# A lookup-and-interaction tower on one core: one transfer of the results, another order at the first lookup, and gathers that no longer wait for TensorE

## The chip, the cores and the metric

The kernel runs on one core of a Trainium2 chip. The metric is the time of one execution on the device in microseconds (us), as the median of several runs. Engines are named as the profile names them: PE (TensorE), PEld (TensorE's weight loads), DVE (VectorE), ACT (ScalarE), POOL (GpSimd) and SP (SyncE, which here only issues transfers). PEq, ACTq and SPq are their queues.

## The reference, cut to what matters

The batch has B = 512 rows. Each row looks up 27 embeddings of 128 numbers. One table has 125000 rows, eight have 12500, twelve have 1250 and six have 1000. Then all pairs of embeddings are multiplied, and a small network with one output follows. All of it is float32.

```python
e = jnp.stack([tbl_f[ids[:, f]] for f in range(27)], axis=1)      # 512 x 27 x 128
z = jnp.einsum('bnd,bmd->bnm', e, e)[:, i, j]                     # the 351 pairs i < j
h = jnp.concatenate([z, dense_ctx], axis=1)                       # 351 + 16
h = jnp.maximum(h @ W_top1 + b_top1, 0.0)                         # 512 x 512
h = jnp.maximum(h @ W_top2 + b_top2, 0.0)                         # 512 x 256
y = h @ W_top3                                                    # 512 x 1
```

## The kernel before, in words

The batch is cut into T = 4 tiles of 128 rows. The embeddings come in two ways.

**Picks.** The twelve smallest tables are read whole, and PE looks the rows up by a product with a one-hot matrix. The first six have 8 chunks of 128 rows, the other six 10. For pick k, SP loads the ids (copied to all partitions) and the table. ACT rounds the table to its high part (lines 580 to 583, `split_high`), and DVE makes the low part (line 508, `split_low`). The one-hot pieces `hot` are made by both: DVE compares ids with row numbers (line 501, `make_hot`; for the first pick also lines 487 and 490, `first_hot`, in halves of the batch), and ACT makes the last two or three chunks by a distance (line 591, `make_last_hot`) and a Relu over all of them (line 598, `finish_last_hot`). PE then multiplies each chunk twice, with the high part and the low part (line 363), and ACT copies the result out of PSUM (line 571, `pick_copy`). `hot` and `parts` have two buffers each, so DVE and ACT wait for the semaphore `picked` of two picks before, which PE raises with the last product of a pick.

**Gathers.** The other fifteen tables, and for the first tile two more, are gathered by POOL with indirect transfers, one for each table and tile: 62 in all (line 320). They go into a ring of ten slots of four features (a "quad"). PE transposes each quad (line 338) and ACT or DVE copies it to `ET` (lines 566 and 481). POOL waits for `filled`, the transposes, only where it would overwrite a slot. In the kernel before it also waits at 19 places for the progress of PE, by three lists of gather numbers: `BEHIND_PICKS` (twelve gathers, each behind a pick), `BEHIND_UNITS` (five, each behind a product unit) and `BEHIND_LAYERS` (two, behind a layer of tile 0). The gathers 44 and 45 wait for units 0 and 1.

**Products.** With `ET` of a tile complete, PE multiplies the features of each pair of rows with themselves. That is two "units" for each tile, eight in all, each of 64 very small products of 54 columns (line 382). After each half of a unit PE raises `multiplied`, and DVE and ACT copy the half to `gram` (lines 516 and 605). SP and ACT write `gram` to DRAM (line 186), and it is read back transposed (line 200) for layer 1 (lines 394 and 409), layer 2 (line 426) and layer 3 (lines 442 and 444).

The order of the work on PE, ACT and DVE is a list written by hand (`steps`, lines 243 to 249): the first ten picks with the transposes of the quads 0 to 8 between them, then units 0 and 1, pick 10, quad 9, pick 11, quads 10 and 11, units 2 and 3, the network of tile 0, and so on to tile 3, whose network ends the program.

**Results.** For tiles 0 to 2 layer 3 gives a column of 128 results (line 442: `h2` is the stationary operand and one column moves), which DVE copies to `y_cols`. For tile 3 it gives a row (line 444), copied to `y_sb`. SP writes the columns to `out` first (line 289), the row when it is ready (line 291), and waits for both.

```python
if number in BEHIND_PICKS:
    pool.wait_ge(picked, BEHIND_PICKS.index(number) + 1)
if number in BEHIND_UNITS:
    pool.wait_ge(multiplied[H - 1], 2 * (BEHIND_UNITS.index(number) + 1))
```

## Time and profile before

| | |
|---|---|
| median of 3 runs | 129.48 us (128.91 to 129.59) |
| the profiled execution | 128.64 us, of which the span on the core is 126.0 us |
| mean granted clock of TensorE | 0.973 of full speed |
| busy share: PE, PEld, DVE, ACT, POOL | 84%, 71%, 59%, 55%, 51% |
| TensorE instructions | 994 products, 994 weight loads |
| POOL's gathers | 62, of 0.99 us on average |

The time of an execution is its span and 2.6 us around it. A row of the timeline gives start and duration in us, the engine, the line, the operation with the tensor that it writes and the one that it reads, how many were merged (x16), and in brackets the idle time before it and what ended that. "remote" there, and "another core or an unknown queue" in the chain, is a wait for which the profile shows no releaser at that time; "issue" is time in which the engine waited for nothing that the profile shows. A row of stretches gives the stretch, its length, then for PE, PEld, DVE, ACT and POOL the busy time and the number of instructions in it, and last PE's granted clock (1.00 is full), the busy share of the DMA engines and GB/s.

### The profile page before, as it was taken

To read this page: it belongs to the slowest core of one execution; us is meant where nothing else is said; L and a number is where in the kernel's file an instruction comes from. 1 tells how busy PE (TensorE), PEld (TensorE's weight loads), DVE (VectorE), ACT (ScalarE), POOL (GpSimd) and SP (SyncE) were. 2 spreads that over 40 slices of the span, in tenths; PEclk is the share of its full clock that TensorE was granted. 3 is DMA by queue.
4 is the path that set the end of the run, shared out by engine and by line. 5 is a ranking of instruction groups with operands and counts; after the bars stand their busy time and mean duration, and the time that the engine had idled before them with its cause. 6 is when DMAs were issued, how large, how long until landed. Compare 5 with 4: busy or idle time off the path is not lost.

```text
span 126.0 us, 2437 instructions
## 1 busy us (share of the span) xinstructions
PE 105.3 (84%) x994; PEld 89.5 (71%) x994; DVE 73.9 (59%) x81; ACT 69.8 (55%) x100; POOL 63.8 (51%) x72
## 2 busy tenths in 40 slices
PE   5996998699999996699663999779969699997970
PEld 5974886388876783486452998767969598996950
DVE  2499994999999949997901791214304225522210
ACT  4069964999999929998970376205202241231110
POOL 2487783775878748783783387355745300004000
PEclk9999999859999999999999599999999999999999
DMA  2998987447777867194371145630542133033100
GB/s 58 241 381 213 294 258 230 133 119 293 270 170 275 256 175 263 44 197 181 72 282 43 29 162 98 213 65 22 182 101 44 47 140 55 7 121 76 7 0 0
DMA packets 13463, 18.32 MB, mean 145 GB/s; under 512 B 8017, under 2 KB 8863, under 8 KB 13452
## 3 DMA queue, kind: packets, MB, share of 16 engines
q1 hardware_dynamic: 9952, 12.90, 33.7%
q0 software_dynamic: 2048, 4.13, 12.0%
q10 hardware_dynamic: 1452, 1.14, 2.8%
q8 instruction: 8, 0.13, 0.6%
q14 instruction: 3, 0.02, 0.1%
HBM read 16.39 MB, written 1.77 MB: 144 GB/s over the span
## 4 chain that ended last, share of the span: by engine, by line
PE 44%; ACT 26%; issue 12%; DMA 8%; another core or an unknown queue 4%; SPq 1%; DVE 1%; ACTq 0%
PE psG L382 15%; PE psG L363 11%; ACT hot L591 9%; ACT parts L583 6%; PE psG L409 5%; ACT hot L598 5%; DMA table<-in_tbl 4%; PE psH L426 4%; PE psT L338 3%; PE psH L363 3%; ACT ET L566 2%; DMA pair_grams<-gram 2%; PE psH L394 2%; ACT ET L571 2%
## 5 line engine op out<-in xcount | busy, mean ns | idle before, releaser
L320 POOL DMA_INDIRECT rows<-in_tbl,ids_sb x62 | 61.5, 991 | 35.9 <-issue 16.5
L363 PE MATMUL psG<-hot,parts 128*128 128x512 f32 (+1 forms) x196 | 50.0, 405 | 5.8 <-issue 2.4
L363 PEld LDWEIGHTS psG<-hot,parts 128*128 128x128 f32 x196 | 36.3, 194 | 16.4 <-issue 8.3
L501 DVE TENSOR_TENSOR hot<-pick_ids,psH 128x1536 fp32r<-128x1536 int32 (+2 forms) x23 | 40.6, 1802 | 4.5 <-remote 4.5
L382 PE MATMUL psG<-ET 128*54 128x54 f32 x512 | 18.6, 226 | 8.6 <-issue 8.2
L382 PEld LDWEIGHTS psG<-ET 128*54 128x54 f32 x512 | 16.3, 140 | 10.9 <-issue 10.3
L591 ACT ACTIVATE hot<-pick_ids,row_no 128x512 fp32r<-128x512 int32 (+1 forms) x30 | 19.2, 703 | 0.6 <-ACT gram L605 0.6
L605 ACT COPY gram<-psG 128x432 f32<-128x432 f32 x8 | 7.3, 912 | 21.5 <-PE psG L382 21.5
L508 DVE TENSOR_TENSOR parts<-table,parts 128x512 fp32r<-128x512 f32 (+1 forms) x24 | 17.1, 752 | 0.0
L516 DVE COPY gram<-psG 128x432 f32<-128x432 f32 x8 | 7.2, 902 | 15.6 <-remote 11.7
L598 ACT ACTIVATE hot<-hot 128x1024 fp32r<-128x1024 f32 (+2 forms) x12 | 14.7, 1223 | 0.3
L583 ACT CAST parts<-table 128x1280 fp32r<-128x1280 f32 (+1 forms) x11 | 12.9, 1176 | 0.0
L571 ACT COPY ET<-psG 128x512 f32<-128x512 f32 (+1 forms) x11 | 6.9, 631 | 8.8 <-remote 5.7
L338 PE MATMUL psT<-ident,rows 128*128 128x128 f32 x62 | 9.3, 273 | 0.0
L200 POOL DMA_DIRECT2D zT<-pair_grams x2 | 1.4, 727 | 15.3 <-DMA pair_grams<-gram 15.3
L566 ACT COPY ET<-psT 128x512 f32<-128x512 f32 (+2 forms) x13 | 7.4, 571 | 2.6 <-PE psT L338 2.0
L338 PEld LDWEIGHTS psT<-ident,rows 128*128 128x128 f32 x62 | 7.5, 140 | 1.2
L426 PE MATMUL psH<-h,w_sb 128*128 128x128 f32 x64 | 8.2, 278 | 0.0
L426 PEld LDWEIGHTS psH<-h,w_sb 128*128 128x128 f32 x64 | 7.6, 191 | 0.2 <-ACT h L620 0.2
L449 PE MATMUL psH<-ident 128*128 128x128 f32 x28 | 6.2, 422 | 1.5 <-POOL ident L298 1.5
L449 PEld LDWEIGHTS psH<-ident 128*128 128x128 f32 x28 | 6.0, 331 | 1.5 <-POOL ident L298 1.5
L531 DVE TENSOR_SCALAR h<-psH,b_sb 128x128 f32<-128x128 f32 x7 | 2.2, 347 | 7.9 <-PE psH L426 4.7
(34 smaller groups left out, 51.1 us busy)
## 6 DMA issues: line engine op xcount, KB each, us to landing
table<-in_tbl SPq DMA_DIRECT2D x6, 640.0 KB
table<-in_tbl SPq DMA_DIRECT2D x6, 512.0 KB
pick_ids<-in_picked_ids SPq DMA_DIRECT2D x11, 256.0 KB
rows<-in_tbl,ids_sb POOLq DMA_INDIRECT x62
pair_grams<-gram SPq DMA_DIRECT2D x4, 216.0 KB, 2.2
pair_grams<-gram ACTq DMA_DIRECT2D x4, 216.0 KB, 2.7
w_sb<-in_w SPq DMA_DIRECT2D x1, 768.0 KB
w_sb<-in_w SPq DMA_DIRECT2D x1, 512.0 KB
```

Of the source, the lines that this page charges most:

```text
L320: pool.indirect_dma_start(out=rows[:, n % RING, x, :], out_offset=None, in_=gathered_tables[f], in_offset=bass.IndirectOffsetOnAxis(ap=ids ...
L338: last = pe.transpose(psT[:, n % 2, x, :], rows[:, n % RING, x, :], ident[:, :])
L363: last = pe.matmul(picked_psum(k), parts[:, k % 2, x, c, :], hot[:, k % 2, c, looked_up(k)], start=x == 0 and c == 0, stop=x == 1 and c == ...
L382: last = pe.matmul(psG[R * h:R * h + S * F, m % 2, bank, S * F * x:S * F * (x + 1)], group, group, start=True, stop=True)
L426: last = pe.matmul(h2_psum(t, n), w2_sb[:, k, P * n:P * (n + 1)], h1[:, k, :], start=k == first, stop=k == end)
L449: pe.matmul(psH[:, 0, 0, :], ident[:, :], ident[:, :], start=True, stop=True)
L501: dve.tensor_tensor(hot[:, k % 2, first:end, looked_up(k)], pick_ids[:, k % TABLES, looked_up(k)].unsqueeze(1).to_broadcast(shape), number ...
L508: dve.tensor_tensor(parts[:, k % 2, 1, first:end, :], table[:, k % TABLES, first:end, :], parts[:, k % 2, 0, first:end, :], ALU.subtract). ...
L566: act.copy(*quad_views(n)).then_inc(et_act, 1)
L583: act.copy(parts[:, k % 2, 0, 0:CH[k], :], table[:, k % TABLES, 0:CH[k], :]).then_inc(high_ready, 1)
L591: act.activation(hot[:, k % 2, c, looked_up(k)], pick_ids[:, k % TABLES, looked_up(k)], ACT.Abs, bias=row_number(k, c), scale=-1.0).then_i ...
L598: act.activation(last, last, ACT.Relu, bias=1.0, scale=-1.0).then_inc(last_hot_ready, 1)
```

## The change

It has five parts.

1. All 512 results are rows: layer 3 has the weights as the stationary operand for every tile, DVE copies each row into one line `y_sb` of 512 numbers, and SP writes it with one transfer at the end.
2. First lookup: the ids of pick 0 come in one transfer on ACT's queue (before: one half on ACT's, one on SP's). DVE makes its pieces for the whole batch at once. ACT makes three pieces of that lookup (before two), and two of them stand before it splits the table.
3. The ids of the gathers lie in the order in which POOL takes them (62 columns, before 68).
4. POOL's 19 waits for PE's progress are taken out. The waits for free slots of the ring stay.
5. The transposes of quad 15 stand before layer 2 of tile 1 (before: behind it).

```diff
-    BY_ACT = [2 if chunks == min(CH) else 3 for chunks in CH]
+    BY_ACT = [2 if chunks == min(CH) and k > 0 else 3 for k, chunks in enumerate(CH)]
-    BEHIND_PICKS = [8, 11, 14, 17, 21, 24, 29, 33, 37, 42, 48, 51]
-    BEHIND_UNITS = [44, 45, 53, 54, 60]
-    BEHIND_LAYERS = [57, 59]
...
-        ids_sb = sb("ids_sb", [P, T, FG + LATE], i32)
+        ids_sb = sb("ids_sb", [P, T * FG + LATE], i32)
...
-        y_sb = table[0:1, 0, 0, 0:P]
-        y_cols = sb("y_cols", [P, T - 1])
+        y_sb = table[0:1, 0, 0:B // D, :].rearrange("o a d -> o (a d)")
...
-        steps += quads(13, 14) + [("layer1", 1)] + quads(14, 15) + [("layer2", 1), ("layer2_end", 1)]
-        steps += quads(15, 17) + [("layer3", 1)] + units(3) + [("write", 3)]
+        steps += quads(13, 14) + [("layer1", 1)] + quads(14, 16) + [("layer2", 1), ("layer2_end", 1)]
+        steps += quads(16, 17) + [("layer3", 1)] + units(3) + [("write", 3)]
...
-                if k == 0:
-                    sp.dma_start(pick_ids[:, 0, B // 2:B], picked_ids[0, B // 2:B].partition_broadcast(V)).then_inc(pick_ids_in[0], 16)
-                else:
+                if k > 0:
...
-            sp.wait_ge(y_ready, T - 1)
-            sp.dma_start(out[0:B - P, :].rearrange("(t p) o -> p (t o)", p=P), y_cols[:, :], allow_slow_non_contiguous=True).then_inc(out_done, 16)
             sp.wait_ge(y_ready, T)
-            sp.dma_start(out[B - P:B, :].rearrange("p o -> o p"), y_sb).then_inc(out_done, 16)
-            sp.wait_ge(out_done, 32)
+            sp.dma_start(out.rearrange("b o -> o b"), y_sb[:, :]).then_inc(out_done, 16)
+            sp.wait_ge(out_done, 16)
...
                 for x, f in enumerate(fs):
-                    if number in BEHIND_PICKS:
-                        pool.wait_ge(picked, BEHIND_PICKS.index(number) + 1)
-                    if number in BEHIND_UNITS:
-                        pool.wait_ge(multiplied[H - 1], 2 * (BEHIND_UNITS.index(number) + 1))
-                    if number == BEHIND_LAYERS[0]:
-                        pool.wait_ge(l1_done, N1)
-                    if number == BEHIND_LAYERS[1]:
-                        pool.wait_ge(l2_done, N2)
                     pool.indirect_dma_start(
                         out=rows[:, n % RING, x, :], out_offset=None, in_=gathered_tables[f],
-                        in_offset=bass.IndirectOffsetOnAxis(ap=ids_sb[:, t, f:f + 1], axis=0),
+                        in_offset=bass.IndirectOffsetOnAxis(ap=ids_sb[:, number:number + 1], axis=0),
...
-                    if t < T - 1:
-                        last = pe.matmul(y_psum(t), h2[:, k, :], w3_sb[:, k:k + 1], start=k == 0, stop=k == N2 - 1)
-                    else:
-                        last = pe.matmul(y_psum(t), w3_sb[:, k:k + 1], h2[:, k, :], start=k == 0, stop=k == N2 - 1)
+                    last = pe.matmul(y_psum(t), w3_sb[:, k:k + 1], h2[:, k, :], start=k == 0, stop=k == N2 - 1)
...
-            def first_hot():
...
+            act.dma_start(pick_ids[:, 0, :], picked_ids[0].partition_broadcast(V)).then_inc(pick_ids_in[0], 16)
...
+            make_last_hot(0, 0, 2)
             split_high(0)
-            make_last_hot(0)
+            make_last_hot(0, 2)
             finish_last_hot(0)
```

ACT's queue at the first lookup, before. `parts` is the split table, `hot` the one-hot pieces.

```order
L626 DMA pick_ids<-in_picked_ids 128x256
L580 CAST parts<-table 128x512 [waits table_in_0,row_no_ready]
L581 CAST parts<-table 128x512
L591 ACTIVATE hot<-pick_ids,row_no 128x512 [waits pick_ids_in_0,first_ids_in]
L591 ACTIVATE hot<-pick_ids,row_no 128x512
```

The same place now.

```order
L589 DMA pick_ids<-in_picked_ids 128x512
L554 ACTIVATE hot<-pick_ids,row_no 128x512 [waits pick_ids_in_0,row_no_ready]
L554 ACTIVATE hot<-pick_ids,row_no 128x512
L546 CAST parts<-table 128x512 [waits table_in_0]
L547 CAST parts<-table 128x512
L554 ACTIVATE hot<-pick_ids,row_no 128x512 [waits pick_ids_in_0]
L561 ACTIVATE hot<-hot 128x1536 [waits distance_ready]
```

Two distances now stand ahead of the split of the table, one behind it, and the Relu that follows covers three pieces.

POOL's queue before, from gather 44 on: each row is a gather (or a few).

```order
L320 DMA rows<-in_tbl,ids_sb 128x128 [waits multiplied_1,filled]
L320 DMA rows<-in_tbl,ids_sb 128x128 [waits multiplied_1]
L320 DMA rows<-in_tbl,ids_sb 128x128
L320 DMA rows<-in_tbl,ids_sb 128x128 [waits filled]
L320 DMA rows<-in_tbl,ids_sb 128x128 [waits picked]
L320 DMA rows<-in_tbl,ids_sb 128x128 x2
L320 DMA rows<-in_tbl,ids_sb 128x128 [waits picked,filled]
```

POOL's queue now, from the first gather on.

```order
L302 DMA rows<-in_tbl,ids_sb 128x128 [waits ids_in,row_int_ready]
L302 DMA rows<-in_tbl,ids_sb 128x128 x35
L302 DMA rows<-in_tbl,ids_sb 128x128 [waits filled]
L302 DMA rows<-in_tbl,ids_sb 128x128 x3
L302 DMA rows<-in_tbl,ids_sb 128x128 [waits filled]
```

The gathers are the same and in the same order; 36 of them stand in a row without any wait but the first, and after that only `filled` is waited for.

## Rows read from the trace of the kernel before

**Rows 1.** The page, part 4: shares of the chain that ended last

```profile
PE 44%; ACT 26%; issue 12%; DMA 8%; another core or an unknown queue 4%; SPq 1%; DVE 1%; ACTq 0%
```

**Rows 2.** Stretches: units 0 and 1 (three rows), 2 and 3, 4, 5, 6 and 7

```profile
62.90:64.30 1.40, 1.32 (x45) 1.22 (x45) 0.17 (x1) 1.40 (x3) 1.09 (x2) 1.00 0.88 347
64.30:68.80 4.50, 1.44 (x16) 0.82 (x17) 0.00 (x0) 1.10 (x1) 2.72 (x3) 1.00 0.36 121
68.80:72.10 3.30, 3.29 (x68) 3.20 (x68) 2.23 (x3) 0.91 (x1) 0.94 (x1) 0.52 0.09 26
81.60:87.00 5.40, 4.26 (x129) 3.77 (x129) 1.41 (x3) 1.36 (x2) 2.83 (x3) 1.00 0.21 45
92.40:95.50 3.10, 2.00 (x66) 1.92 (x65) 1.11 (x3) 0.00 (x0) 1.18 (x2) 1.00 0.39 78
96.00:100.00 4.00, 2.86 (x66) 2.33 (x66) 0.42 (x2) 0.90 (x1) 1.95 (x3) 1.00 0.19 51
106.80:110.20 3.40, 3.38 (x129) 3.33 (x129) 1.55 (x3) 0.92 (x1) 0.00 (x0) 1.00 0.11 18
```

**Rows 3.** Timeline of POOL: gathers 28, 43, 44 and the last

```profile
43.93 1.28 POOL L320 DMA_INDIRECT rows<-in_tbl,ids_sb  x1 [0.30 <-issue]
...
66.69 0.94 POOL L320 DMA_INDIRECT rows<-in_tbl,ids_sb  x1 [0.30 <-issue]
69.94 0.94 POOL L320 DMA_INDIRECT rows<-in_tbl,ids_sb  x1 [2.31 <-PE psG L382]
...
98.08 0.94 POOL L320 DMA_INDIRECT rows<-in_tbl,ids_sb  x1 [0.30 <-issue]
```

**Rows 4.** Timeline around the end of pick 6: PE, ACT

```profile
42.39 0.60 PE L338 MATMUL psT<-ident,rows 128*128 128x128 f32 x4
...
46.86 0.66 ACT L571 COPY ET<-psG 128x512 f32<-128x512 f32 x1 [2.44 <-remote]
```

**Rows 5.** Source line 320, POOL's gathers, and what ended the idle time before

```profile
L320 POOL DMA_INDIRECT rows<-in_tbl,ids_sb x62: 938/944/1403, 4.7 to 98.1; - x62
  issue: 16.5, 51
  remote: 7.4, 4
  PE psG L382: 7.0, 5
  PE psT L338: 2.0, 1
```

**Rows 6.** Timeline of PE at the end of unit 5

```profile
98.13 0.34 PE L382 MATMUL psG<-ET 128*54 128x54 f32 x5 [0.38 <-issue]
98.86 0.39 PE L382 MATMUL psG<-ET 128*54 128x54 f32 x6 [0.39 <-issue]
99.62 0.29 PE L382 MATMUL psG<-ET 128*54 128x54 f32 x2 [0.37 <-issue]
```

**Rows 7.** Timeline of the first lookup: SP, DVE, ACT

```profile
1.23 0.41 SPq L261 DMA_DIRECT2D pick_ids<-in_picked_ids  x1
5.85 0.95 DVE L490 TENSOR_TENSOR hot<-pick_ids,psH 128x768 fp32r<-128x768 int32 x1 [0.85 <-DMA pick_ids<-in_picked_ids]
7.32 0.62 ACT L580 CAST parts<-table 128x512 fp32r<-128x512 f32 x1 [4.53 <-DMA table<-in_tbl]
8.37 1.33 ACT L591 ACTIVATE hot<-pick_ids,row_no 128x512 fp32r<-128x512 int32 x2
9.73 1.06 ACT L598 ACTIVATE hot<-hot 128x1024 fp32r<-128x1024 f32 x1
```

**Rows 8.** Waits of SP's queue for transfers

```profile
SPq L200 <- DMA pair_grams<-gram: 4.5, 2, 2.3
SPq L85 <- DMA out_y<-table: 2.8, 1, 2.8
```

**Rows 9.** DMA queues in the stretch from 108 to 109 us

```profile
q8 instruction: 1, 0.02, 8.2%
```

More of the change, by code:

```diff
@@ L497, in make_hot @@
                 own = CH[k] - BY_ACT[k]
-                for first, end in ((0, HOT_SPLIT), (HOT_SPLIT, own))[k == 0:]:
+                for first, end in ((0, HOT_SPLIT), (HOT_SPLIT, own)):
                     shape = [V, end - first, how_many(k)]
@@ L583, in split_high, with make_last_hot @@
                     act.copy(parts[:, k % 2, 0, 0:CH[k], :], table[:, k % TABLES, 0:CH[k], :]).then_inc(high_ready, 1)
[L585 to L588 removed]
+            def make_last_hot(k, first=0, end=None):
                 act.wait_ge(pick_ids_in[k], 16)
[L590 removed]
+                for c in range(CH[k] - BY_ACT[k], CH[k])[first:end]:
                     act.activation(hot[:, k % 2, c, looked_up(k)], pick_ids[:, k % TABLES, looked_up(k)], ACT.Abs, bias=row_number(k, c),
@@ L718 @@
         "in_dense": np.ascontiguousarray(np.asarray(inputs["dense_ctx"]).T),
-        "in_ids": np.ascontiguousarray(ids[:, gathered].reshape(-1, 128, len(gathered)).transpose(1, 0, 2)),
+        "in_ids": np.ascontiguousarray(np.concatenate([ids[:128, gathered]] + [ids[b:b + 128, gather] for b in range(128, len(ids), 128)], 1)),
         "in_picked_ids": np.ascontiguousarray(ids[:, pick].T),
```

24 lines of the change are left out of this document (3 added, 21 removed).

## The prediction

> **What bounds the kernel.** I read the chain of waits first, then the stretches, and POOL's timeline. The chain's largest owners are PE with 44% and ACT with 26%, and 12% is "issue", time for which no wait is shown [rows 1]. The stretches show where PE has such time, the 512 short products of the units, and what goes with it [rows 2]. Units 6 and 7 (128 products) take 3.4 us, and POOL does nothing. Every other pair of units has gathers beside it and is longer. Units 0 and 1 take 9.2 us from 62.9 to 72.1: 45 products in the first 1.4 us, then 16 in 4.5 us, then the rest at 0.52 of the clock, once PE has idled. Units 2 and 3 take 5.4 us, unit 4 3.1 and unit 5 some 3.9, where two of them take 3.4 when POOL is still. And the slow stretch of unit 0 ends, at 68.8, 1.2 us after gather 43 has ended at 67.63; the next gather waits for the unit and starts at 69.94 [rows 3]. So while gathers are issued one behind the other, PE gets through some 50 of these short products and then only a few at a time.
>
> The picks show the same in another form [rows 4]. The transposes behind pick 6 start at 42.39, so its last product is out by then, but ACT, which waits for `picked`, goes on at 46.86 only, idle for 2.44 us without a named releaser. POOL's gather 28 ends at 45.21 [rows 3] and the next one waits for the same semaphore; the release comes 1.6 us after. What PE reports arrives late while gathers run, and soon after they stop. I have no direct row for the mechanism; that GpSimd's stream holds up TensorE is my reading of seven such places.
>
> **The change part by part.** The sum is made against the profiled execution of 128.64 us; the median of the runs is 0.84 us above, and I add the difference to that median.
>
> *POOL's waits out.* A gather takes 0.94 us with 0.30 us of "issue" before it [rows 5]. Ten times POOL waited for something else, 7.4 + 7.0 + 2.0 = 16.4 us, and once longer on "issue" (16.5 us for 51, so 1.2 us more than 51 times 0.30). Without them each still has its 0.30, so 16.4 - 3.0 + 0.9 = 14.3 us go. The ring does not hold POOL: the slots of the last seven quads are those of the quads 0 to 6, transposed among the picks. So the last gather ends not at 99.0 but at 84.7 us, and from the first one to there POOL has no pause. Nobody waits for gathers on the chain, so their being earlier gives nothing by itself.
>
> What is collided with counts. Units 4 and 5 and most of 2 and 3 come to lie behind the last gather, and take what units 6 and 7 take: 5.3 - 3.4 = 1.9, 3.1 - 1.7 = 1.4 and 3.9 - 1.7 = 2.2, together -5.5 us. Units 0 and 1, though, now run wholly beside gathers. After the 45 products up to 64.25, 83 are left. The price of each is open, for no row shows more than 4.5 us of such a stretch. Bounds: 16 in 4.5 us (3.5 for each us, [rows 2]), and unit 5's 11 products from 98.13 to 99.62 (7.4, [rows 6]). I take both together, 27 in 6.0 us, 4.5 for each us, since the first row is the same place and the second shows it without w1's transfer. 83 / 4.5 = 18.4 us, to 82.7 instead of 72.15: +10.5 us. At 7.4 it is +3.3. At 3.5 the gathers end first (84.7 + 1.1, then the rest at full rate), about +13.9.
>
> *First lookup.* SP issues one transfer less ahead of the first table, which is 0.41 us and the gap [rows 7], so the table is in perhaps 0.45 us sooner, if the fuller transfer of ids does not take the bandwidth. ACT's work from table to finished pieces was two casts, two distances (1.24) and a Relu (1.06), 3.4 us. Now it is two casts (1.14), one distance (0.62) and a Relu over three (1.06 x 1.4, so 1.49): 0.2 less. The two distances ahead start with the ids, by 5.85 at the latest, and end by 7.1. That makes ACT -0.4 (0 to -0.7). DVE had done half of its first piece before 5.85 and starts later with one chunk less to do, 0.3 us later in the worst case. Since DVE and ACT share the pace of the picks, I put -0.2 (bounds -0.7 and +0.3). PE's `half_hot` wait goes with it.
>
> *One transfer of results.* The columns' transfer ran beside layer 1 of tile 3, and its completion is in SP's last wait: 2.8 us, where `gram`'s two writes took 2.25 each [rows 8]. If the many 4-byte writes held it up, the single one needs 2.25: -0.5; I take that, bounds 0 and -0.9. The Trainium skill's page "DMA: Bandwidth & Descriptors", section "Queues, rings and completion order", says a completion increment lands only after every earlier write of that DMA engine; by it the gain would be there, and the trace's 2.8 against 2.25 agrees.
>
> *With one answer: nothing.* Layer 3 in rows has as many products as before. DVE's row copies are 0.1 us longer than columns and have the reads of `gram` or units to hide behind. Ids in order change 62 columns for 68 in a transfer that is done before POOL starts. Quad 15 ahead of layer 2 leaves PE's sum as it was; its copy by ACT comes sooner, but unit 6 waits for quad 16, on DVE.
>
> Sum: +10.5 - 5.5 - 0.2 - 0.5 = **+4.3 us**, so 132.9 us against the profiled 128.64, and against the median 129.48 **133.8 us**.
>
> **The rivals.** A change of 0.5% (0.65 us) is about what a measurement of this kernel can tell from none.
>
> *PE recovers beside the gathers: faster.* If the few at a time turn out nearer 7.4 for each us, or stop by themselves, units 0 and 1 cost +3.3 or nothing and the rest is gain: 129.48 + 3.3 - 6.2 = 126.6, or 123.3. It decides at 83 products in 14.6 us, 5.7 for each us, between my two rows, which is why it has a large chance. For it: in the first 1.4 us of unit 0 PE ran at full rate though POOL was busy for 1.09 of them [rows 2]. Against: in each of the four slow places the slowness lasted until after a gather ended. The Trainium skill's page "DMA: Bandwidth & Descriptors", section "Rules for kernel authors", advises to issue a DMA early and wait for it late; by it the waits should go, and the result would be on this side. The stretches speak against that rule here.
>
> *The stalls are PE's own: no difference.* If its instruction supply were short, they would stay where they are, and only start and end count: -0.7, 128.8. Against: one instruction block is fetched within 108 to 109 us [rows 9], while units 6 and 7 run without a gap. The Trainium skill's page "Runtime: NRT & Kernel Launch", section "Instruction fetch mechanics", says such a refill is mostly hidden, and this row agrees. In this case the change would do little of what it says.
>
> *The picks suffer as well: slower still.* POOL's three pauses in the picks were each followed by the release of `picked`, 1.5 to 1.6 us after. Without pauses `picked` may stay out longer, and ACT and DVE stand. One such place cost 2.4 us [rows 4]; three more of them give 133.8 + 2.4 to 7.2, so 136 to 141.
>
> **How the numbers follow.** My case, units 0 and 1 stretched, has 0.43, with a range of its own from 130 to 137 (rates 5.2 and 3.5). The picks too: 0.17. Recovery: 0.33. PE's own stalls: 0.07, on the edge of 0.5%. So faster 0.34, same 0.06, slower 0.60. The range for 8 in 10 goes from 124.5, which leaves out the best end of the recovery, to 138.5, which leaves out the worst of the picks. It is wide because its middle, 127 to 130, is the least likely part.
>
> **What would show it.** Gathers without a pause and the last one ending near 85. Units 0 and 1 with some 45 quick products, then groups of about five with "issue" before each, until past 80; no DVE or ACT copy of `gram` before that. Units 2 to 5 at 1.7 us each. The first Relu of ACT ending near 10.4, not 10.8. SP's last wait at about 2.2. I am wrong if units 0 and 1 take under 15 us with POOL busy beside them, or if units 4 and 5 still have gaps when no gather runs.

## The result and the profile after

The changed kernel takes **150.09 us** (median of 10 runs, 149.05 to 150.85). The kernel before, run beside it, takes 129.08 us (127.55 to 129.59). The ratio is 1.167, 95% interval 1.162 to 1.173, so it is slower by 21 us. The prediction had the direction right (133.8 us, slower with 0.60), but the time lies far above its range, which ended at 138.5. The profiled execution took 150.12 us with a span of 148.2, against 128.64 and 126.0. Executions in which TensorE's clock was disturbed are left out of all ratios in this document; the medians count every execution, and the traces of e8, e12 and e18 are of such executions.

The page of the changed kernel shows where the time went before any query: the 40 slices of 3.7 us (digits are tenths of busy time).

```profile
PE   5979970972120000079999799979999999999794
...
DVE  2599909300000000599969999678714343254211
ACT  4589705600000000399968999997834214313110
POOL 2378777777777771178766787100000000000300
PEclk9999998576555555557999999999999999999999
```

From slice 9 to slice 16 DVE and ACT stand, in the middle of the picks. PE is busy for one or two tenths of the slices 10 to 12 and not at all from 13 to 17. The only engine that works is POOL. The shares of the chain, which answer to [rows 1], give the name of that time:

```profile
PE 32%; another core or an unknown queue 28%; ACT 23%; DMA 9%; issue 5%; SPq 1%; DVE 0%; ACTq 0%
```

It was 4% before. The same chain in order of time shows that it is nearly one piece (start, length in us, what):

```profile
17.57 4.68 another core or an unknown queue
...
28.28 32.51 another core or an unknown queue
...
98.64 3.41 PE psG L362 x128
```

For 32.5 us ACT waits for a semaphore that nobody visible raises. The timeline of ACT has the instruction, the copy of a finished pick out of PSUM, which waits for `picked`; it answers to the 2.44 us of [rows 4]. Counted along ACT's queue it is the copy of pick 2 (the copies of the picks 0 and 1 start at 13.67 and 22.27):

```profile
60.81 0.61 ACT L537 COPY ET<-psG 128x512 f32<-128x512 f32 x1 [32.53 <-remote]
```

PE's timeline up to there. L343 are the products of the picks, L320 the transposes. The first row is pick 2 with its 16 products, the second the transposes of quad 1; pick 3 starts at 26.06:

```profile
16.61 3.88 PE L343 MATMUL psG<-hot,parts 128*128 128x512 f32 x16
20.49 0.66 PE L320 MATMUL psT<-ident,rows 128*128 128x128 f32 x4
26.06 5.89 PE L343 MATMUL psG<-hot,parts 128*128 128x512 f32 x14 [4.91 <-DVE hot L468]
32.10 0.39 PE L343 MATMUL psG<-hot,parts 128*128 128x512 f32 x1 [0.16 <-issue]
34.20 0.39 PE L343 MATMUL psG<-hot,parts 128*128 128x512 f32 x1 [1.71 <-issue]
36.30 0.37 PE L320 MATMUL psT<-ident,rows 128*128 128x128 f32 x1 [1.71 <-issue]
37.70 0.47 PE L320 MATMUL psT<-ident,rows 128*128 128x128 f32 x1 [1.03 <-issue]
41.20 0.37 PE L320 MATMUL psT<-ident,rows 128*128 128x128 f32 x1 [3.02 <-issue]
43.30 0.37 PE L320 MATMUL psT<-ident,rows 128*128 128x128 f32 x1 [1.73 <-issue]
63.87 6.24 PE L343 MATMUL psG<-hot,parts 128*128 128x512 f32 x16 [20.19 <-ACT parts L549]
```

Pick 2 is through PE at 20.5, yet ACT learns of it at 60.81, 40 us later. Pick 3 is through at 34.6, with the last instructions one by one and up to 3 us of "issue" before each; pick 4 then needs what ACT has not copied and split yet. When the wait ended is seen against POOL's timeline (gathers 39, 40 and the last), which answers to [rows 3]:

```profile
55.26 0.94 POOL L302 DMA_INDIRECT rows<-in_tbl,ids_sb  x1 [0.30 <-issue]
62.47 0.94 POOL L302 DMA_INDIRECT rows<-in_tbl,ids_sb  x1 [6.27 <-remote]
...
91.75 1.28 POOL L302 DMA_INDIRECT rows<-in_tbl,ids_sb  x1 [0.31 <-issue]
```

Forty gathers stream from 5.71 us without a pause. Then the ring stops POOL at 56.20. The slot that it wants was freed by the transposes of quad 1, which PE had done at 21.15, but POOL does not see that before 62.47: their semaphore is as late as the one for ACT. 4.6 us after POOL stops, ACT is released. The last gather ends at 93.03.

The same trace limits what this shows. From 62.47 to 93.03 POOL issues the other 22 gathers, most at the same distance, with one pause of 1.45 us (six of them take 1.13 to 1.46 us; of those between 27.80 and 56.20 none takes over 0.95). Beside them PE does the picks 4 to 9 and ACT copies each 0.6 to 4.1 us after its last product starts. And the copy of pick 1 came at 22.27, 5.9 us after that pick was through, without any stop of POOL. So gathers without a rest do not always hold TensorE up until they stop, and what starts the long hold-up near 20 us is not shown.

Behind the gathers all is as clean as units 6 and 7 were in [rows 2] (units 0 and 1, 2 and 3, 4, 5):

```profile
98.64 3.41 PE L362 MATMUL psG<-ET 128*54 128x54 f32 x128 [0.95 <-issue]
110.75 3.41 PE L362 MATMUL psG<-ET 128*54 128x54 f32 x128
119.55 1.81 PE L362 MATMUL psG<-ET 128*54 128x54 f32 x64
121.82 1.81 PE L362 MATMUL psG<-ET 128*54 128x54 f32 x64
```

The ten picks and nine quads ahead of unit 0 end with these transposes, before (first row) and now:

```profile
61.22 0.49 PE L338 MATMUL psT<-ident,rows 128*128 128x128 f32 x3
97.20 0.49 PE L320 MATMUL psT<-ident,rows 128*128 128x128 f32 x3
```

The accounts by stage: PE is through with them at 97.7 instead of 61.7, +36.0 us. What follows takes 50.5 us instead of 64.3, -13.8. Together +22.2, the difference of the spans.

At the first lookup, answering to [rows 7], ACT:

```profile
5.25 1.33 ACT L554 ACTIVATE hot<-pick_ids,row_no 128x512 fp32r<-128x512 int32 x2 [2.46 <-DMA pick_ids<-in_picked_ids]
...
8.43 1.49 ACT L561 ACTIVATE hot<-hot 128x1536 fp32r<-128x1536 f32 x1
```

The Relu ends at 9.9, not 10.8. At the end SP's last wait, which answers to [rows 8], is 0.9 instead of 2.8 us:

```profile
SPq L82 <- DMA out_y<-table: 0.9, 1, 0.9
```

### The profile page after: what moved, and what is told of

It is laid out like the page before. It is cut to its first block, busy times and chain, and to the rows that moved or that the text cites. A ratio compares the mean times of both kernels' runs of the same rounds, so it can differ in the third digit from the quotient of the medians.

```text
span 148.2 us, 2431 instructions
## 1 busy us (share of the span) xinstructions
PE 105.0 (71%) x994; PEld 87.8 (59%) x994; DVE 73.8 (50%) x80; ACT 71.5 (48%) x101; POOL 63.9 (43%) x72
## 4 chain that ended last, share of the span: by engine, by line
PE 32%; another core or an unknown queue 28%; ACT 23%; DMA 9%; issue 5%; SPq 1%; DVE 0%; ACTq 0%
PE psG L362 9%; PE psG L343 8%; ACT hot L554 8%; ACT parts L549 6%; DMA table<-in_tbl 6%; ACT hot L561 4%; PE psH L406 4%; PE psG L389 4%; ACT ET L537 3%; PE psT L320 3%; PE psH L343 2%; DMA pair_grams<-gram 2%; PE psH L374 2%; DMA zT<-pair_grams 2%
## 5 line engine op out<-in xcount | busy, mean ns | idle before, releaser
L343 PE MATMUL psG<-hot,parts 128*128 128x512 f32 (+1 forms) x196 | 53.3, 423 | 29.7 <-ACT parts L549 20.2
L343 PEld LDWEIGHTS psG<-hot,parts 128*128 128x128 f32 x196 | 38.6, 206 | 42.2 <-issue 31.0
L468 DVE TENSOR_TENSOR hot<-pick_ids,psH 128x1536 fp32r<-128x1536 int32 (+3 forms) x24 | 41.8, 1780 | 43.6 <-remote 40.1
L554 ACT ACTIVATE hot<-pick_ids,row_no 128x512 fp32r<-128x512 int32 (+1 forms) x31 | 19.8, 698 | 3.1 <-DMA pick_ids<-in_picked_ids 2.5
L320 PE MATMUL psT<-ident,rows 128*128 128x128 f32 x62 | 10.3, 282 | 7.5 <-issue 7.5
L561 ACT ACTIVATE hot<-hot 128x1536 fp32r<-128x1536 f32 (+2 forms) x12 | 15.1, 1258 | 0.3
L362 PE MATMUL psG<-ET 128*54 128x54 f32 x512 | 13.9, 213 | 1.0 <-issue 0.9
L362 PEld LDWEIGHTS psG<-ET 128*54 128x54 f32 x512 | 13.2, 130 | 2.0 <-issue 1.3
L320 PEld LDWEIGHTS psT<-ident,rows 128*128 128x128 f32 x62 | 7.7, 143 | 9.0 <-issue 7.7
L389 PE MATMUL psG<-zT,w_sb 125*128 125x128 f32 (+1 forms) x48 | 6.2, 281 | 0.6 <-DMA zT<-pair_grams 0.4
```

Of the source, the lines that this page charges most:

```text
L320: last = pe.transpose(psT[:, n % 2, x, :], rows[:, n % RING, x, :], ident[:, :])
L343: last = pe.matmul(picked_psum(k), parts[:, k % 2, x, c, :], hot[:, k % 2, c, looked_up(k)], start=x == 0 and c == 0, stop=x == 1 and c == ...
L362: last = pe.matmul(psG[R * h:R * h + S * F, m % 2, bank, S * F * x:S * F * (x + 1)], group, group, start=True, stop=True)
L389: last = pe.matmul(h1_psum(t, n), w1_sb[0:ROWS[c], c, P * n:P * (n + 1)], zT[0:ROWS[c], t, c, :], start=c == 0, stop=c == NC - 1)
L468: dve.tensor_tensor(hot[:, k % 2, first:end, looked_up(k)], pick_ids[:, k % TABLES, looked_up(k)].unsqueeze(1).to_broadcast(shape), number ...
L554: act.activation(hot[:, k % 2, c, looked_up(k)], pick_ids[:, k % TABLES, looked_up(k)], ACT.Abs, bias=row_number(k, c), scale=-1.0).then_i ...
```

## The experiments

After the result the theory was A: a stream of gathers without a rest keeps the other engines from seeing TensorE's progress, in picks and units alike, until the stream stops. The rivals were that another part of the change did it, that POOL's load in general or the DMA traffic did it, and later what kind of rest is needed. All ratios below are against the kernel before, run on the same chip.

### Which part of the change

**Waits out alone (e1).** The kernel before without the waits for PE's progress, and nothing else changed.

```diff
-                    if number in BEHIND_PICKS:
-                        pool.wait_ge(picked, BEHIND_PICKS.index(number) + 1)
...
-                    if number == BEHIND_LAYERS[1]:
-                        pool.wait_ge(l2_done, N2)
```

> The kernel before with nothing changed but GpSimd's 19 waits taken out. Theory A (the waits are the whole loss: without a pause in its stream of gathers, GpSimd holds up what TensorE reports, until the ring stops the stream): 148 to 153 us, with one wait of ACT of 25 to 35 us for picked, and the last gather of the first stream (number 39 or 40) ending shortly before its release. Theory B (the new order at the first lookup, with its later gathers, sets the stall off): within 2% of 129 us here.

Measured: 150.91 us against 127.42, ratio 1.186 (1.178 to 1.195). The waits, by length (in total, times, longest):

```profile
DVE hot L493 <- remote: 36.8, 4, 30.8
ACT ET L563 <- remote: 36.2, 4, 29.8
```

As theory A expected. Taking out the waits alone gives the whole loss, with the same signature.

**All but the waits (e2).** The changed kernel with the three lists and the waits put back.

```diff
+                    if number in BEHIND_PICKS:
+                        pool.wait_ge(picked, BEHIND_PICKS.index(number) + 1)
...
```

> The changed kernel with the 19 waits put back: parts 1, 2, 3 and 5 of the change alone. Theory A: no long wait; the transfer of results gives 1.9 us (the last wait of SP 0.9 instead of 2.8), the first lookup 0 to 0.7, so 126.5 to 128 us. Theory B: over 140 us.

Measured: 126.54 us, ratio 0.994 (0.990 to 0.998). The other four parts together gain a little.

**One transfer alone (e3).** The kernel before with part 1 of the change: rows for every tile, one transfer.

```diff
-                    if t < T - 1:
-                        last = pe.matmul(y_psum(t), h2[:, k, :], w3_sb[:, k:k + 1], start=k == 0, stop=k == N2 - 1)
-                    else:
...
-            sp.dma_start(out[0:B - P, :].rearrange("(t p) o -> p (t o)", p=P), y_cols[:, :], allow_slow_non_contiguous=True).then_inc(out_done, 16)
...
+            sp.dma_start(out.rearrange("b o -> o b"), y_sb[:, :]).then_inc(out_done, 16)
```

> The kernel before with one transfer of results and nothing else. If the columns' 4-byte writes hold up the end: SP's last wait falls from 2.8 to about 0.9 us and the time by 1.5 to 2.2 us, to about 127.2. If the 2.8 us is the price of any last write here: no difference (under 0.3 us).

Measured: 126.08 us, ratio 0.988 (0.982 to 0.994), and SP's last wait is 0.9 us. This is the best kernel with all of the work in it.

**First lookup alone (e4).** The kernel before with part 2 of the change.

```diff
...
-            split_high(0)
-            make_last_hot(0)
+            make_last_hot(0, 0, 2)
+            split_high(0)
+            make_last_hot(0, 2)
```

> The kernel before with the new order at the first lookup and nothing else. By its own steps ACT's first Relu ends 0.8 us sooner (9.9 instead of 10.8) and pick 1 up to 0.4 us sooner; but the next wait for picked (until 20.7 in the kernel before) may take it back: -0.7 to +0.3 us, so 128.4 to 129.4.

Measured: 128.70 us, ratio 1.009 (1.005 to 1.013): a small loss of 1.1 us, outside the -0.7 to +0.3 that was expected. ACT's Relu ends at 9.7 us, where it ends at 10.3 in the kernel with only the one transfer, so the step did what it was to do. But PE's picks are 0.3 to 0.4 us later by 23 and 38 us (group starts 23.65 and 38.50 against 23.30 and 38.07). Why is not settled, and these 0.4 us are less than the loss.

### Picks or units, pauses or progress

**POOL's own pauses (e5).** The changed kernel; after every sixth gather up to 48 POOL clears a scratch of 128x2048 (1.83 us) and waits for that, not for PE.

```diff
+                    if number in (6, 12, 18, 24, 30, 36, 42, 48):
+                        pool.memset(scratch[:, :], 0.0).then_inc(rested, 1)
+                        pool.wait_ge(rested, number // 6)
```

> The changed kernel, still without any wait of GpSimd for TensorE, but with eight pauses of GpSimd's own making: after every sixth gather up to the 48th it fills a scratch tensor of 2048 columns and waits for that (about 2 us, an estimate from the 0.20 us for 128 columns, taken as mostly fixed). Theory C (any pause in the stream lets TensorE's reports through): no wait of ACT for picked over 8 us, and a time of 125 to 136 us, of which some is the pauses themselves. Theory D (it has to be a wait tied to TensorE's progress): the long wait stays, over 145 us.

Measured: 142.21 us against 129.67, ratio 1.095 (1.084 to 1.107). The time lies between the ranges of the theories C and D. The picks are free, unit 0 starts at 62.8 as before. The loss has moved to the units. Units 0 and 1, with a rest after each six gathers beside them, take 10.5 us (9.2 before). Units 2 and 3 take 21.9 us (83.4 to 105.3), with an ACT wait of 18.9; beside them run the gathers 48 to 61, which have no rest left between them. So POOL need not wait for PE's progress: a rest of another cause, after each six gathers, is enough for the picks.

**Plain transfers (e6).** The changed kernel with each gather replaced by a plain transfer of 128 rows from POOL's queue.

```diff
-                    pool.indirect_dma_start(
-                        out=rows[:, n % RING, x, :], out_offset=None, in_=gathered_tables[f],
-                        in_offset=bass.IndirectOffsetOnAxis(ap=ids_sb[:, number:number + 1], axis=0),
-                    ).then_inc(gathered[n], 16)
+                    pool.dma_start(rows[:, n % RING, x, :], gathered_tables[f][P * t:P * (t + 1), :]
+                                   ).then_inc(gathered[n], 16)
```

> The changed kernel with a plain transfer of 128 rows in the place of each gather, also issued by GpSimd, in the same number and size (64 KB) and with the same waits; the rows are the wrong ones. Theory E (any stream of transfers that GpSimd describes holds TensorE up): a long wait for picked again, over 140 us. Theory F (only the gathers, by their ids, do): no wait over 5 us, and under 130 us.

Measured: 108.32 us against 129.67, ratio 0.834 (0.827 to 0.842). The same bytes and the same queue, and no wait without a named releaser anywhere; TensorE's clock is full throughout. The transfers take 0.54 us each and POOL waits for the ring three times, 9.2 us in all; the last one is issued by 47.9. Units 0 and 1:

```profile
56.97 3.41 PE L360 MATMUL psG<-ET 128*54 128x54 f32 x128 [0.43 <-issue]
```

For the picks this rules out the DMA traffic and POOL's transfers as such. For the units it says nothing, since no transfer of POOL runs beside them here. It also shows a thing the profile of before hid: that kernel, too, gives away up to some 21 us to its gathers.

**Waits behind the picks only (e7).** The changed kernel with the twelve waits of `BEHIND_PICKS`, without those of units and layers.

```diff
+                    if number in BEHIND_PICKS:
+                        pool.wait_ge(picked, BEHIND_PICKS.index(number) + 1)
```

> The changed kernel with the twelve waits behind picks put back, and the seven behind units and layers left out. If the picks' waits are what keeps the kernel going: no wait of ACT for picked over 6 us. Units 0 and 1 then have gathers 42 to 47 beside them; by the prediction's sum they take longer than the 9.2 us of before, 12 to 18 us, and the time is 128 to 134 us. If the units' waits matter as much as the picks' do: over 140 us.

Measured: 142.09 us, ratio 1.094 (1.085 to 1.104), so the units' waits matter too. The picks are as before, and units 0 and 1 do what the prediction said, a quick start and then a few products at a time:

```profile
63.27 1.59 PE L365 MATMUL psG<-ET 128*54 128x54 f32 x48 [0.66 <-issue]
65.25 0.37 PE L365 MATMUL psG<-ET 128*54 128x54 f32 x6 [0.39 <-issue]
66.72 0.32 PE L365 MATMUL psG<-ET 128*54 128x54 f32 x4 [1.10 <-issue]
...
75.28 2.76 PE L365 MATMUL psG<-ET 128*54 128x54 f32 x53 [0.37 <-issue]
87.66 1.41 PE L365 MATMUL psG<-ET 128*54 128x54 f32 x48
```

Units 0 and 1 take 14.8 us. Units 2 and 3, which begin at 87.66, take 18.2, with gathers beside them to 101.4.

### What in the stream does it

**Every second gather a plain transfer (e9).**

```diff
+                    if number % 2 == 1:
+                        pool.dma_start(rows[:, n % RING, x, :], gathered_tables[f][P * t:P * (t + 1), :]
+                                       ).then_inc(gathered[n], 16)
+                    else:
```

> The changed kernel with every second gather replaced by a plain transfer of 128 rows of the same table on the same queue (so half the rows are the wrong ones and the output is not the reference's). The stream has no pause of POOL in it: an indirect gather of 0.94 us, 0.30 us, a plain one of 0.54 us, 0.30 us, and so on. Theory G1, any stream of transfers that POOL issues without a rest keeps TensorE's reports back once gathers are in it: ACT still waits over 15 us for the pick's semaphore and the time is 135 to 150 us. Theory G2, each gather holds TensorE up for its own sake and what stands between two gathers is enough of a pause if it is a plain transfer: no ACT wait in the picks over 3 us, and 108.3 (all plain) plus at most what the product units lose, so 110 to 122 us.

Measured: 108.19 us against 127.12, ratio 0.850 (0.841 to 0.859): G2, with a time below its range. The gathers go on to 67.9, one every 1.85 us. Units 0 and 1 start at 56.87 and take 3.41 us, so only two gathers fall beside them, one from 56.95 to 58.64 and the first of these:

```profile
59.50 0.98 POOL L306 DMA_INDIRECT rows<-in_tbl,ids_sb  x1 [0.30 <-issue]
60.48 0.56 POOL L303 DMA_DIRECT2D rows<-in_tbl  x1
61.35 0.99 POOL L306 DMA_INDIRECT rows<-in_tbl,ids_sb  x1 [0.30 <-issue]
```

**Half the rows (e11).** The changed kernel, each gather with 64 rows.

```diff
-                        out=rows[:, n % RING, x, :], out_offset=None, in_=gathered_tables[f],
+                        out=rows[0:P // 2, n % RING, x, :], out_offset=None, in_=gathered_tables[f],
...
```

> The changed kernel with gathers of 64 rows instead of 128 (the other half of each slot is zero, so the output is not the reference's; POOL clears that half once ahead of the first gather, some 4 us). If the hold-up goes by the number of gather instructions or by POOL being without a rest, it stays: ACT waits over 15 us for a pick's semaphore, 140 to 152 us. If it goes by the descriptors that the gathers write, half of them leave room: no wait over 5 us, 112 to 130 us. The duration of one gather (0.94 us with 128 rows) tells in addition whether POOL's time goes by rows.

Measured: 151.06 us, ratio 1.186 (1.174 to 1.199). ACT waits 32.6 us in one piece. A gather takes 0.907 instead of 0.944 us. So half the rows change nothing: it goes by the gather instructions and not by the bytes or rows that they move.

**A small plain transfer behind each quad, or behind every second gather (e12, e13).** All 62 gathers stay; 17 or 31 transfers of 16 bytes are added.

```diff
+                    if x == len(fs) - 1:
+                        pool.dma_start(spare[:, number, :], gathered_tables[0][0:1, 0:4]).then_inc(spare_in, 16)
```

> The changed kernel with one plain transfer of 16 bytes on POOL's queue behind the gathers of each quad (17 more instructions, into memory that nobody reads). Theory K, a plain transfer of POOL lets TensorE's reports out, whatever its size: no ACT wait over 3 us in the picks, the gathers end 17 x 0.84 = 14 us later than without, near 98 to 100, and since the last units stand near 89 in the kernel with all plain transfers, the time is 110 to 120 us. Theory L, it was the distance between gathers (2.1 instead of 1.24 us on average) and not the kind of the instruction between them: gathers in fours stay locked, an ACT wait over 10 us, 135 to 150 us.

Measured: 145.15 us against 129.24 (142.33 to 146.84 in four runs, so no interval): the time of theory L. The picks ahead of unit 0 are free (their last transposes end at 62.4). But units 0 and 1 take 22.8 us, to 85.7, with ACT waiting 20.6 us in one piece, and pick 10 behind them is late as well: its last product starts at 92.9 and its copy at 99.9, after the last gather.

```diff
+                    if number % 2 == 0:
+                        pool.dma_start(spare[:, number, :], gathered_tables[0][0:1, 0:4]).then_inc(spare_in, 16)
```

> As the one with a plain transfer of 16 bytes behind each quad, but behind every second gather (31 more). Theory K: no lock at all; the last gather ends at 5.7 + 62 x 1.24 + 31 x 0.84 = 108.6 us if the small transfer takes what the large one took, so the last units wait for it, some 19 us later than in the kernel with plain transfers only: 122 to 130 us; if the small transfer is shorter (0.2 us), 110 to 116. Theory L: the mean distance of gathers is 1.66 us, between the two cases seen, so a partial lock, 120 to 145 us, with ACT waits without a named releaser of over 5 us.

Measured: 133.22 us, ratio 1.032 (1.023 to 1.042), again in the range of L and not in that of K. The longest wait without a named releaser is 6.8 us. POOL is busy to the end of the gathers, at 104.0, and that now costs as well: the last units start at 113.1 instead of 89.0. The picks ahead of unit 0 obey K, the units do not.

**A version on the base of before, with a plain transfer for each quad (e15).**

The edit is e12's, made to e3 with its waits out.

> The version that should beat both kernels under theory K: the kernel before with the one transfer of results (the first lookup as before, since the new order cost 0.9% alone), POOL's 19 waits out, and a plain transfer of 16 bytes behind the gathers of each quad. Theory K: 109 to 119 us, about 1 us less than the changed kernel with the same addition. Theory L: 135 to 150 us, as with the waits out alone (150.9).

Measured: 145.35 us, ratio 1.125 (1.119 to 1.130). Theory L again, and a miss for the same reason: units 0 and 1 start at 59.48, 3.6 us earlier than with the waits, and then go by fives.

**Two memsets in place of every second gather (e14).** 31 gathers, no plain transfer.

```diff
+                    if number % 2 == 1:
+                        pool.memset(scratch[:, D * (number // 2):D * (number // 2 + 1)], 0.0)
+                        pool.memset(rows[:, n % RING, x, :], 0.0).then_inc(zeroed, 1)
+                    else:
```

> The changed kernel with every second gather left out and two small memsets of POOL in its place (0.2 us each; those slots are zero, so the output is not the reference's). 31 gathers, nearly as far apart as in the kernel where every second was a plain transfer, but with POOL's own arithmetic between them and no transfer. Theory K (the plain transfer does it): ACT still waits over 5 us for reports of TensorE in the picks, 120 us or more. Theory L (distance, or any other instruction between): no such wait, 107 to 112 us.

Measured: 108.03 us, ratio 0.837 (0.833 to 0.841), with no such wait at all, so theory K falls. POOL's timeline:

```profile
19.65 0.95 POOL L308 DMA_INDIRECT rows<-in_tbl,ids_sb  x1 [0.16 <-issue]
20.61 0.22 POOL L305 MEMSET scratch<- 128x128 f32 x1
20.75 0.22 POOL L306 MEMSET rows<- 128x128 f32 x1
21.13 0.95 POOL L308 DMA_INDIRECT rows<-in_tbl,ids_sb  x1 [0.16 <-issue]
```

The picks are free with a gather every 1.48 us and only memsets between. But these gathers end at 55.5, before unit 0, so the run says nothing of the units.

**One memset behind each of 62 gathers, or two (e16, e17).**

```diff
+                    pool.memset(scratch[:, 128 * slot:128 * (slot + 1)], 0.0).then_inc(rested, 1)
```

> The changed kernel with all 62 gathers and one memset of POOL (128x128, 0.2 us, into memory nobody reads) behind each. Where two gathers follow each other POOL's row shows 0.30 us between them and the next starts 1.25 us after the last; with one memset between I expect a start every 1.35 to 1.4 us. Theory M, it is a gather directly behind a gather that holds TensorE up: no stall, the gathers end near 90, the last units stand near 89 to 91, 108 to 111 us. Theory L, the distance between gathers decides, with a threshold between 1.25 and the 1.5 us of the kernel with 31 gathers: at 1.35 part of the stall stays, mostly in the units, 115 to 135 us. Theory N, it is how many gathers there are in all (31 in both clean runs): locked as before, 140 to 152 us.

Measured: 147.65 us against 129.31, ratio 1.140 (1.135 to 1.145). The time is theory N's, the picture is not. A gather starts every 1.34 us. No ACT wait without a named releaser is longer than 1.5 us until the last pick ahead of unit 0. Then the same picture as in the changed kernel stands at another place. Pick 9 is through PE at 58.2 and the transposes behind it at 58.55, yet ACT copies pick 9 at 75.62 only:

```profile
58.06 0.49 PE L326 MATMUL psT<-ident,rows 128*128 128x128 f32 x3
```

```profile
75.62 0.60 ACT L543 COPY ET<-psG 128x512 f32<-128x512 f32 x1 [15.31 <-remote]
```

PE stood all that time, so it is not the short products that began this one, and POOL had not stopped: its gathers go on to 92.5. PE then has to wait for the copy:

```profile
76.33 1.70 PE L368 MATMUL psG<-ET 128*54 128x54 f32 x30 [17.77 <-issue]
79.15 0.33 PE L368 MATMUL psG<-ET 128*54 128x54 f32 x1 [1.12 <-issue]
81.97 0.25 PE L368 MATMUL psG<-ET 128*54 128x54 f32 x1 [2.49 <-issue]
```

From 79 on PE gives one product of 0.25 us for every 1 to 3 us. At 96.02, 3.5 us after the gathers end, it goes on at full rate.

> As e16 with two such memsets behind each gather, so the spacing of the clean run with 31 gathers, 1.5 us from start to start, but 62 gathers: the last one ends near 5.7 + 62 x 1.52 = 100 us. Theories L and M: no stall, but the last units wait for the last quad until 101.5 instead of 89, 17 us from there to the end: 119 to 122 us. Theory N (the number of gathers): 140 us or more.

Measured: 138.64 us, ratio 1.071 (1.066 to 1.076). A gather every 1.48 us. The picks are done by 58.7, the units go by three to six products each 0.75 us:

```profile
60.91 0.35 PE L372 MATMUL psG<-ET 128*54 128x54 f32 x5 [0.41 <-issue]
61.66 0.33 PE L372 MATMUL psG<-ET 128*54 128x54 f32 x4 [0.41 <-issue]
```

Theory N (the number of gathers) expected 140 us or more, the others 122 at most, so none of the three gave this time; for the picks N falls. For the units the loss falls with the distance of gathers. Units 0 and 1 take 24 us at 1.34 us (76.3 to 100.2, after 17.8 us of standing), 14.0 at 1.48 (58.7 to 72.7), 7.7 in e13 (62.7 to 70.4; a pair of gathers takes 3.10 us there, so 1.55 each), and 3.4 at 1.85, where only two gathers fell beside them. The kind of the instruction between was not varied apart from the distance there, so which of the two counts stays open.

### Better schedules

**Gathers kept off the units (e8).** The kernel before with the one transfer and `BEHIND_UNITS = {40: 2, 48: 4, 54: 6}` (gather: units done), no waits for layers.

```diff
-    BEHIND_UNITS = [44, 45, 53, 54, 60]
-    BEHIND_LAYERS = [57, 59]
+    BEHIND_UNITS = {40: 2, 48: 4, 54: 6}
...
```

> The kernel before with one transfer of results, and with GpSimd's waits behind units and layers set anew so that no gather runs beside units 0 to 3: gather 40 waits for unit 1, gather 48 for unit 3, gather 54 for unit 5. If gathers beside the units are what makes them slow: units 0 and 1 take 3.4 us together instead of 9.2, at full clock, units 2 and 3 also 3.4, and the time is 119 to 123 us. If the stall is only moved to the gathers' lateness (the last of them near 100 us): 124 to 127 us.

Measured: 130.87 us against 129.67, ratio 1.000 (0.996 to 1.005), a miss. Units 0 and 1 are clean, 3.41 us as expected. But the gathers 40 to 47 last until 77.9 and reach into units 2 and 3 (77.2 to 83.4), and the next ones run beside unit 4.

**A ring of 17 slots and gates moved (e10).**

```diff
-    RING = 10
+    RING = 17
-    BEHIND_PICKS = [8, 11, 14, 17, 21, 24, 29, 33, 37, 42, 48, 51]
-    BEHIND_UNITS = [44, 45, 53, 54, 60]
-    BEHIND_LAYERS = [57, 59]
+    BEHIND_PICKS = [8, 12, 16, 20, 24, 28, 33, 38, 43]
+    BEHIND_UNITS = {47: 2, 53: 4, 58: 6}
...
```

> A version that should beat both kernels, by the theory that a gather costs nothing beside the picks if POOL rests now and then, and costs most beside the short products. The kernel before with the one transfer of results, a ring of 17 slots instead of 10 (so POOL never waits for a free slot), and other gates: the gathers 8, 12, 16, 20, 24, 28, 33, 38 and 43 wait for the picks 0 to 8, gather 47 for unit 1, gather 53 for unit 3, gather 58 for unit 5. All quads of the tiles 0 to 2 (gathers 0 to 46) are then out before unit 0. Expected if that theory holds: units 0 and 1, 2 and 3, 4 and 5 near 3.4 us a pair but for what falls beside the gathers 47 to 61, span near 119 us, time 119 to 123.5 us. Rival: four or five gathers with short rests between them lock TensorE's reports as in the changed kernel (a rest of POOL has to be longer than these): an ACT wait over 5 us in the picks and 130 us or more. Second rival: the loss only moves, as it did with gates at 40, 48 and 54: 125 to 128 us.

Measured: 128.41 us against 127.12, ratio 1.009 (1.003 to 1.014). A miss. Units 2 and 3 are clean, but the picks end late: pick 8 is copied 8.0 us after its last product starts, and unit 0 starts at 71.2, against 63.1 with the one transfer alone. That shorter rests of POOL do this is likely, not shown.

**One memset behind each gather, and gates at the units (e18).** The edit is shown against e10.

```diff
-    BEHIND_PICKS = [8, 12, 16, 20, 24, 28, 33, 38, 43]
-    BEHIND_UNITS = {47: 2, 53: 4, 58: 6}
+    BEHIND_UNITS = {37: 2, 44: 4, 47: 5}
...
+                    pool.memset(scratch[:, 128 * slot:128 * (slot + 1)], 0.0).then_inc(rested, 1)
```

> A last try for a version that beats both kernels, from what e16 and e17 showed: one memset behind each gather keeps the picks free of the hold-up though POOL never rests, but the units are not free even with two memsets, so gathers have to be off the units. The kernel before with the one transfer of results, a ring of 17 slots, one memset of 128x128 behind each gather, no waits for picks or layers, and three gates: gather 37 waits for unit 1, gather 44 for unit 3, gather 47 for unit 4. Expected: the picks end near 57 as in e16, units 0 and 1 in 3.4 us, the gathers 37 to 43 from 61 to 71, units 2 and 3 near 72 in 3.4 us, and the last gather at 104 or so (15 gathers of 1.41 us from 83), then 17.2 us of tail and 0.6 of transposes: 122 to 126 us. Rival: the stretch from gather 47 on locks unit 5 and the layers behind it, as unit 0 in e16, until it ends: the time then is 126 to 131 us, no better than the one transfer alone (126.1).

Measured: 136.47 us against 127.63, ratio 1.067 (1.056 to 1.077). Units 2 to 4 are clean, but PE waits 11.0 us for gathered rows and the last gather starts at 113.7: the cure costs POOL's time, of which there is too little. The rival came true as well, in the layers, and the time is above its range. Layer 1 of tile 1 is through PE at 107.3, but DVE's Relu behind it waits until 115.76, 1.1 us after the last gather has ended, and layer 2 starts then:

```profile
DVE h L513 <- remote: 16.2, 1, 16.2
```

```profile
116.42 3.78 PE L421 MATMUL psH<-h,w_sb 128*128 128x128 f32 x16 [8.29 <-issue]
```

So a memset behind each gather does not protect the layers either. None of the three versions beats the one transfer alone.

## Why the prediction was wrong

**The failed step is the price of the stream in the picks.** The sum of +4.3 us put it at nothing. A rival with a chance of 0.17 priced it as "One such place cost 2.4 us [rows 4]; three more of them give 133.8 + 2.4 to 7.2, so 136 to 141". The runs showed +36.0 us on the picks, with one wait of 32.5 us, and taking out the waits alone gives the whole loss. That late reports of PE would hold ACT and DVE up was read rightly; its size was not. Every late place in the rows of before had been ended by one of POOL's pauses, "the release comes 1.6 us after", and the change took the pauses out. Here the wait, once it had begun, ended only when POOL stopped: from 28.3 to 60.8. I counted places where I should have measured the stream that was left. The bound from above was in my own count: gathers without a pause to 84.7. Even so a stream without a pause is not the whole condition, as the 22 gathers from 62.47 on show, and why the hold-up got long where it did stays open.

**The direction was luck for the case that the sum was made from.** Its +10.5 us on units 0 and 1 did not occur; these took 3.41 us. Slower came out by the rival with 0.17.

**A slip in the chances.** The text gives 130 to 137 us to its own case, for the rates 5.2 and 3.5. By its own sum 5.2 gives 131.4.

**"The ring does not hold POOL"** was false, though its reason was right: quad 1 was transposed in time, by 21.15. Its semaphore was late, and gather 40 waited 6.27 us for it. The last gather ended at 93.0, not 84.7; the first one also started 1.0 us later (5.71). Whether the release at 60.8 would have come without this stop is not shown.

**Units 2 to 5, -5.5: right.** They took 3.41, 1.81 and 1.81 us, which is 5.3 less than the prediction's figures of before.

**Units 0 and 1, +10.5: not seen in the changed kernel, right in kind in e7.** There they came behind the last gather and gained 5.8 us. With the picks kept free (e7) they took 14.8 us instead of 9.2, so +5.6, within the bounds of +3.3 to +13.9. The rate was sized wrong: 27 products in the 10.0 us from 65.25 to 75.28 are 2.7 for each us, under my lower bound of 3.5. In e7 units 2 and 3 were hit as hard; there the gathers lasted to 101.4, beyond the 84.7 by which I had put these units down as clean.

**One transfer, -0.5 (0 to -0.9): too small.** Alone it gives 1.2% (0.6 to 1.8), 1.5 us, and the last wait falls by 1.9. I had taken the writes of `gram`, 2.25 us, as the price of a single transfer; it is 0.9. The Trainium skill's page "DMA: Bandwidth & Descriptors", section "Rules for kernel authors", says to join many small transfers into one; the run agrees, though all of it is 2 KB.

**First lookup, -0.2 (-0.7 to +0.3): wrong in sign.** Alone it costs 0.9% (0.5 to 1.3), 1.1 us. ACT's part was better than worked out (the Relu 0.9 us earlier than in [rows 7], for 0 to 0.7). Where the rest was lost is not settled.

**The rivals.** "PE recovers beside the gathers" (0.33) fell at e7. The Trainium skill's page "DMA: Bandwidth & Descriptors", section "Rules for kernel authors", advises to issue a DMA early and wait for it late, and by that the waits would have gone; here the waits out alone cost 18.6%, and the measurement decides. "The stalls are PE's own" (0.07) fell at the plain transfers: the same 994 products without one stall.

## What to carry to other kernels

When a stall in the profile ends with another engine's pause, do not price the removal of that pause by the stall's length now: the pause cut the stall short. The bound from above is the length of the stream that is left. A queue of indirect gathers on GpSimd is not free even where nobody waits for its rows. Here breaks after six gathers or less kept most picks free, and no kind of break but few gathers kept the short products free. Test such waits one group at a time before taking them for useless. Replacing the gathers by plain transfers of the same size, which fetch other rows, is a cheap test of what they cost in all.

## What the runs showed of the hardware

- Indirect gathers of GpSimd that followed each other at 1.25 us, 0.30 of it "issue", held TensorE up in two ways. Its semaphore stayed out (in the changed kernel 40 us from the end of pick 2 to ACT's release), and it got few instructions (single ones with up to 3 us of "issue" before each). The release came 4.6 us after the gathers stopped. It is not so always: the 22 gathers from 62.47 on, most at the same distance, let each pick's copy start within 4.1 us. Plain transfers of GpSimd, 0.54 us each, beside the picks left no such wait.
- A release can also come while the gathers go on. With one memset behind each gather (1.34 us from start to start) a pick's semaphore stayed out for 17 us and came at 75.6, with gathers to 92.5.
- The rows of a gather did not count: 64 or 128 rows gave 151.1 and 150.1 us.
- In the ten picks ahead of unit 0 (products of about 0.4 us) no hold-up of tens of us was left with a 1.83 us memset after six gathers, a 16-byte transfer after four or two, or two 0.22 us memsets after each. With one such memset the last of these picks was held for 17 us, and with the transfer after four, pick 10, behind the units, for 7. In the units (128 products in 3.4 us when nothing runs beside) all of these left a loss. Only fewer gathers did not, and there just two of them fell beside the units. Why picks and units differ is not shown by any run.
- "remote" and "another core or an unknown queue" in this program on one core stood mostly for such a late semaphore of TensorE. TensorE's granted clock was at half (1.2 instead of 2.4 GHz) from 24.6 to 31.2 us, with TensorE idle from 21.15 to 26.06, and again from 34.8 to 68.8, where it was busy for 6.5 of 34.0 us. The mean is 0.862 against 0.973, and 1.0 with plain transfers.
